# Attention and mixture-of-experts kernel on one Trainium2 core: row maxima over 512 keys in one VectorE instruction, their split in PSUM, a narrower bias

### What does this kernel compute?

```
xn = layernorm(x)
q, k, v = heads(xn @ Wq), heads(xn @ Wk), heads(xn @ Wv);  rope(q), rope(k)
scores = q @ k^T / sqrt(16) + bias[bucket(q_pos - k_pos)]   # 32 buckets
scores = where(causal, scores, -1e9)
s = softmax(scores) @ v @ Wo
logits = xn @ router^T; top 2 of 8 experts, weights renormalized
g = silu(sum over the 2 of  w_e * (silu(gate_e) * up_e) @ down_e)
out = x + s * g
```

### Which lines change?

- For every tile of queries that sees 512 keys or more, the maximum over 512 keys was a TENSOR_REDUCE over the 256 far keys and a fused add-and-maximum over the 256 near ones. It is now one fused add-and-maximum over 512 keys, whose table operand is an all-zero table for the first 256 and the bias table of the head for the last 256. There are 20 such pairs in a unit. `mp` has two columns per row tile in place of three.
- `mr`, the remainder in the split of the maxima, was in SBUF and is now in columns 128 to 255 of the PSUM bank that holds the transposed maxima. TensorE waits for the end of the whole split, and no longer for `mr` alone, before it writes that bank again.
- `add_bias` adds over 240 columns in place of 256 (28 of its 32 calls in a unit; the other four have 128 columns).
- The bias tables are two tensors, [128, 16, 240] and [128, 17, 256], loaded in stage b by two DMAs in each of 16 loop rounds, where it was one DMA in each of 32. GpSimd sets the zero table once.

```diff
+DMAX = 113
+WB = P + DMAX - 1
@@ phase_b, SyncE
+            def tables(h):
+                sp.dma_start(att["bias"][:, bass.ds(h, 1), :]..., skewed[bass.ds(2 * h, 1), :, 0:WB]...)
+                sp.dma_start(att["biasT"][:, bass.ds(h + 1, 1), :]..., skewed[bass.ds(2 * h + 1, 1), :, 0:2 * P]...)
-            with sp.Fori(1, NX // U - 1) as i:
+            with sp.Fori(1, H + 1) as i:
                 for j in range(U):
                     body(i, j)
-                sp.dma_start(att["bias"][:, bass.ds(i - 1, 1), :]..., skewed[bass.ds(i - 1, 1), :, 0:2 * P]...)
+                tables(i - 1)
+            with sp.Fori(H + 1, NX // U - 1) as i:
+                for j in range(U):
+                    body(i, j)
@@ phase_b, GpSimd
+            nc.gpsimd.memset(att["biasT"][:, 0, :], 0.0).then_inc(far_zero, 1)
@@ phase_c
-        mp = sb("mp", [P, G * T, 3])
+        mp = sb("mp", [P, G * T, 2])
-        mr = sb("mr", [G * T, P])
@@ take, TensorE
                 elif it[0] == "mT":
-                    pe.wait_ge(mr_ready, (u + (1 + k)) + 1)
+                    pe.wait_ge(m_ready, (u + (1 + k)) * 3 + 3)
@@ maxi, VectorE
                     wn = min(2 * P, keys)
-                    if keys > wn:
+                    if wn < keys < 4 * P:
                         V.tensor_reduce(out[:, :, 1], bank[:, :, 0:keys - wn], AX.X, ALU.max)
                     else:
                         v.sem_inc(passed, 1)
                     for h in range(per):
+                        e = 1 + (j % NG) * G + h0 + h
+                        if keys == 4 * P:
+                            scores = bank[:, h, :].rearrange("p (z k) -> p z k", z=2)
+                            table = biasT[:, 0:e + 1:e, :]
+                        else:
+                            scores, table = bank[:, h, keys - wn:keys], biasT[:, e, 2 * P - wn:2 * P]
                         ins = V.tensor_tensor_reduce(
-                            out=bank[:, h, keys - wn:keys], in0=bank[:, h, keys - wn:keys],
-                            in1=biasT[:, (j % NG) * G + h0 + h, 2 * P - wn:2 * P],
+                            out=scores, in0=scores, in1=table,
                             scale=1.0, scalar=LOWEST, op0=ALU.add, op1=ALU.max,
                             accum_out=out[:, h, 0:1])
                 else:
-                    ins = V.tensor_reduce(out[:, :, 2], bank, AX.X, ALU.max)
+                    ins = V.tensor_reduce(out[:, :, 1], bank, AX.X, ALU.max)
@@ mT, VectorE
-                src = bank[0:G * T, 0:P]
+                src, mr = bank[0:G * T, 0:P], bank[0:G * T, P:2 * P]
@@ add_bias, VectorE
-                w = min(2 * P, S - kt * P)
+                w = min(WB, S - kt * P)
```

More of the change, by code:

```diff
@@ L497, in phase_b @@
         y_stored = [sem(f"y_stored{n}") for n in range(2)]
+        far_zero = sem("far_zero")
         def fixed(t):
@@ L526, in _ @@
                       .rearrange("n (p r) -> n p r", p=P))
-            assert NX // U - 2 == 2 * H
+            assert NX // U - 2 >= H
+            def tables(h):
+                sp.dma_start(att["bias"][:, bass.ds(h, 1), :].rearrange("p o r -> p (o r)"),
+                             skewed[bass.ds(2 * h, 1), :, 0:WB].rearrange("o p r -> (o p) r")
+                             ).then_inc(att["loaded"], 16)
+                sp.dma_start(att["biasT"][:, bass.ds(h + 1, 1), :].rearrange("p o r -> p (o r)"),
+                             skewed[bass.ds(2 * h + 1, 1), :, 0:2 * P].rearrange("o p r -> (o p) r")
+                             ).then_inc(att["loaded"], 16)
             for j in range(U):
@@ L534, in _ @@
             sp.dma_start(att["xT"][:], xT_dram[0]).then_inc(att["loaded"], 16)
-            with sp.Fori(1, NX // U - 1) as i:
+            with sp.Fori(1, H + 1) as i:
                 for j in range(U):
                     body(i, j)
-                sp.dma_start(att["bias"][:, bass.ds(i - 1, 1), :].rearrange("p o r -> p (o r)"),
-                             skewed[bass.ds(i - 1, 1), :, 0:2 * P].rearrange("o p r -> (o p) r")
-                             ).then_inc(att["loaded"], 16)
+                tables(i - 1)
+            with sp.Fori(H + 1, NX // U - 1) as i:
+                for j in range(U):
+                    body(i, j)
             for j in range(U):
@@ L549, in body @@
                 pool.dma_start(ys[bass.ds(t * P, P), :], y[:, j % 2, :]).then_inc(y_stored[j % 2], 16)
+            nc.gpsimd.memset(att["biasT"][:, 0, :], 0.0).then_inc(far_zero, 1)
             loop(pool, body)
+            pool.wait_ge(far_zero, 1)
             for n in range(2):
@@ L704, in phase_c @@
         ident, wqkv, cos, sin = att["ident"], att["wqkv"], att["cos"], att["sin"]
-        tables = att["bias"][:].rearrange("p (h c) r -> p h c r", c=2)
-        bias, biasT = tables[:, :, 0], tables[:, :, 1]
+        bias, biasT = att["bias"], att["biasT"]
         xT = att["xT"]
@@ L1160, in mT @@
                     v.wait_ge(m_loaded, u * 48)
-                src = bank[0:G * T, 0:P]
+                src, mr = bank[0:G * T, 0:P], bank[0:G * T, P:2 * P]
                 V.tensor_scalar(mpart[0][:], src, -1.0, None, ALU.mult).then_inc(m_ready, 1)
                 v.wait_ge(m_ready, u * 3 + 1)
-                V.scalar_tensor_tensor(out=mr[:], in0=src, scalar=-1.0, in1=mpart[0][:], op0=ALU.mult,
+                V.scalar_tensor_tensor(out=mr, in0=src, scalar=-1.0, in1=mpart[0][:], op0=ALU.mult,
                                        op1=ALU.subtract).then_inc(mr_ready, 1)
                 v.wait_ge(mr_ready, u + 1)
-                V.tensor_copy(mpart[1][:], mr[:]).then_inc(m_ready, 1)
+                V.tensor_copy(mpart[1][:], mr).then_inc(m_ready, 1)
                 v.wait_ge(m_ready, u * 3 + 2)
-                V.tensor_tensor(mpart[2][:], mr[:], mpart[1][:], ALU.subtract).then_inc(m_ready, 1)
+                V.tensor_tensor(mpart[2][:], mr, mpart[1][:], ALU.subtract).then_inc(m_ready, 1)
             def add_bias(u, j, q, kt, h):
                 v.wait_ge(st_full, u * NP + q + 1)
-                w = min(2 * P, S - kt * P)
+                w = min(WB, S - kt * P)
                 V.tensor_tensor(st_ps[q % NS][:, 0:w], st_ps[q % NS][:, 0:w],
@@ L1529, in build @@
                 "sin": [P, T, 2 * G * HD],
-                "bias": [P, 2 * H, 2 * P],
+                "bias": [P, H, WB],
+                "biasT": [P, 1 + H, 2 * P],
                 "xT": [P, KD, S],
@@ L1566, in shape_constants @@
     bucket = np.where(rp < exact, rp, np.minimum(large, NBUCKET - 1))
+    assert (bucket[dist >= DMAX] == NBUCKET - 1).all()
     fone = np.zeros((NBUCKET + 1, NREL), f32)
```

### What does the profiler show before the change?

How to read it: one execution, slowest core, us unless ns; L and a number is a source line. 1 busy time by engine, 2 the same in 40 slices (tenths; PEclk the granted TensorE clock), 3 DMA queues, 4 the chain that set the end, 5 groups by cost and what they waited for, 6 DMA issues and landing times. The chain is left out here.

```text
span 2160.1 us, 42810 instructions
## 1 busy us (share of the span) xinstructions
PE 1805.2 (84%) x10133; PEld 962.3 (45%) x10134; DVE 1617.4 (75%) x5510; ACT 1046.9 (48%) x2563; POOL 920.6 (43%) x985
## 2 busy tenths in 40 slices
PE   3441799999996889989888898899899899988767
PEld 3431466666654344444444444344444444442256
DVE  5664233333337999999999899999899999999545
ACT  1110233333322466656666665666566566656522
POOL 3776111111116445554554555455545545553200
PEclk7555899999996899999999999999999999999989
DMA  5774332332324244343433443353344344333099
GB/s 190 271 259 170 133 96 96 96 100 97 100 78 61 40 89 71 58 88 62 71 70 70 68 83 63 59 97 53 70 81 69 54 87 75 55 70 50 26 307 325
DMA packets 178707, 219.23 MB, mean 101 GB/s; under 512 B 60567, under 2 KB 136602, under 8 KB 176460
## 3 DMA queue, kind: packets, MB, share of 16 engines
q1 hardware_dynamic: 159308, 164.97, 35.4%
q0 software_dynamic: 19200, 51.93, 7.1%
HBM read 95.83 MB, written 76.69 MB: 80 GB/s over the span
## 5 line engine op out<-in xcount | busy, mean ns | idle before, releaser
L1239 ACT ACTIVATE c_prob<-c_ps 128x512 f32<-128x512 f32 (+3 forms) x1536 | 672.3, 497 | 468.0 <-DVE c_ps L1174 460.4
L1043 PE MATMUL c_ps<-c_qst,c_kst 99*128 99x512 bf16 (+3 forms) x1536 | 468.6, 344 | 66.0 <-ACT c_prob L1239 54.7
L1026 PE MATMUL c_ps<-c_kst,c_qst 96*128 96x512 bf16 (+3 forms) x1536 | 434.4, 350 | 33.4 <-issue 15.7
L1174 DVE TENSOR_TENSOR c_ps<-c_ps,att_bias 128x256 f32<-128x256 f32 (+1 forms) x1024 | 401.6, 417 | 57.2 <-PE c_ps L1043 51.8
L1144 DVE CUSTOM_DVE_ANT_0 c_ps<-c_ps,att_bias 128x256 f32<-128x256 f32 (+1 forms) x1024 | 405.6, 411 | 11.2 <-PE c_ps L1026 10.4
L1053 PE MATMUL c_ps<-c_prob,c_vst 128*32 128x512 f32 (+3 forms) x3072 | 333.3, 507 | 49.8 <-ACT c_prob L1239 46.6
L1043 PEld LDWEIGHTS c_ps<-c_qst,c_kst 99*128 99x128 bf16 x1536 | 145.6, 99 | 441.2 <-ACT c_prob L1239 295.6
L1139 DVE TENSOR_REDUCE c_mp<-c_ps 128x1 f32<-128x256 f32 (+1 forms) x768 | 300.6, 391 | 6.7 <-PE c_ps L1026 6.5
L658 DVE SCALAR_TENSOR_TENSOR b_ga<-b_th,b_ps 128x256 f32<-128x256 f32 x136 | 57.3, 421 | 279.5 <-ACT b_th L629 279.5
L574 PE MATMUL b_ps<-ffn_wgu,b_xT 128*128 x544 | 258.6, 598 | 0.9 <-ACT b_xT L622 0.4
L1150 DVE TENSOR_REDUCE c_mp<-c_ps 128x1 f32<-128x384 f32 (+3 forms) x352 | 214.5, 633 | 16.1 <-PE c_ps L1026 16.0
(11 more groups left out here) (139 smaller groups left out, 2235.7 us busy)
## 6 DMA issues: line engine op xcount, KB each, us to landing
c_qst<-c_part SPq DMA_DIRECT2D x192, 128.0 KB, 5.1
c_kst<-c_part SPq DMA_DIRECT2D x192, 128.0 KB, 5.8
b_xt<-queue_x SPq DMA_DIRECT2D x136, 128.0 KB, 2.1
tiles_y<-b_y POOLq DMA_DIRECT2D x136, 128.0 KB, 2.2
a_xb<-in_x SPq DMA_DIRECT2D x8, 1024.0 KB, 6.5
xT<-a_xT SPq DMA_DIRECT2D x8, 1024.0 KB, 12.2
att_xT<-xT SPq DMA_DIRECT2D x8, 1024.0 KB, 7.2
gate<-c_z SPq DMA_DIRECT2D x32, 256.0 KB, 2.7
```

What stands on the lines that cost most here:

```text
L1026: ins = M.matmul(bank[:, c:c + keys], qst[0:KROWS, j % NG, h, qt * P:(qt + 1) * P], kst[0:KROWS, j % NG, h, k0:k0 + keys], start=True, sto ...
L1043: M.matmul(st_ps[q % NS][:, 0:e - c], kst[0:KROWS + MROWS, j, h, kt * P:(kt + 1) * P], qst[0:KROWS + MROWS, j, h, kt * P + c:kt * P + e], ...
L1174: V.tensor_tensor(st_ps[q % NS][:, 0:w], st_ps[q % NS][:, 0:w], bias[:, j * G + h, 0:w], ALU.add).then_inc(biased, 1)
L1239: nc.scalar.activation(prob[:, (kt * G + h) % PS, c:e], st_ps[q % NS][:, 0:e - c], ACT.Exp).then_inc(exped, 1)
```

### What were the times without the change?

| | |
|---|---|
| median of 3 runs | 2161.28 us |
| the profiled execution, its own time | 2161.83 us |
| its span | 2160.1 us |
| TensorE busy | 1805.2 us (84%) |
| VectorE busy | 1617.4 us (75%) |
| ScalarE busy | 1046.9 us (48%) |
| GpSimd busy | 920.6 us (43%) |
| the exp in stage c (L1239), 1536 times | busy 672.3 us, idle before it 468.0 us, 460.4 us of it released by `add_bias` (L1174) |
| `add_bias` (L1174), 1024 times | busy 401.6 us, idle before it 57.2 us |
| stage b, 300 to 500 us | TensorE busy 200.00 of 200.00 us, VectorE 77.75 us |

### What was predicted before the run?

VectorE's instruction list was taken to set the pace of stage c. The split's 37 us and half of the other 54, 27 us, sum to 64: 2161 - 64 = 2097; predicted 2098 us, between 2070 and 2135.

### What happened to the run time?

New time over old: 0.9848, so faster.

The changed kernel takes 2130.52 us (median of 4 runs, 2129.51 to 2133.36); the kernel before, run beside it, 2162.89 us (2161.16 to 2168.73). The ratio is 0.9848, 95% interval 0.9826 to 0.987: 32 us less, half of the 64 that I forecast.

The account below looks back on a forecast made before the run.

Parts of the forecast that it names:

- What VectorE's instructions would take: Stage c, each unit: fused maximum 0.61 us for 0.67, bias adds 0.47 us less, split's last step about 0.28 for 1302 ns.
- Everything waits for VectorE there, so this passes to the end in full: The split with mr in PSUM, in stage c: 1.15 us less in each of 32 units, 37 us in all.
- The other 54 us pass only in part, I take half, 27 us: Fused maximum and narrower bias adds in stage c: 1.7 us a unit, half counted because TensorE is close behind VectorE.
- Stage b unchanged: Stage b is bound by TensorE and the loads of the tables are hidden, so nothing changes there.
- the later release of the PSUM bank free: TensorE's later reuse of the bank of transposed maxima costs nothing once the split is short.
- The slower end: Fused instruction streams its two-part operand slower, 1.3 ns more per added column: about 2280 us; chance of slower 0.05.

### Why the change made the kernel 32 us faster, where 64 were forecast

The main cause of the gain is the split of the maxima with its remainder in PSUM: it ends 1.24 us earlier at the border between two units, where the other engines wait for VectorE. The main reason why the gain was half of the forecast is that the fused maximum and the narrower bias brought 9 us, where I had counted 27: they shorten VectorE's list mostly in a part of the unit in which TensorE is the fuller engine. The five borders at which the loops jump back gained nothing, and TensorE's half clock, which the forecast left out, moved from the border into work. The measured time lies near the slow end of my range of 2070 to 2135 us, and I had not taken its width from any of these: that the range holds the result is partly luck.

**What VectorE's instructions would take: right.** I had forecast 0.61 us for the fused maximum from start to start in place of 0.67, 0.28 us for the last step of the split in place of 1302 ns on average, 0.15 us less for the copy ahead of it, and about 16 ns less for each of the 28 wide bias adds of a unit. In the kernel after they take 0.61 us, 0.28 us, 279 ns in place of 426 for the copy, and 420 ns in place of 437 for the bias add. VectorE's busy time fell from 1617.4 to 1553.0 us.

**The cause of the slow split: it stands behind GpSimd.** I had read only that two operands in SBUF were slow. The trace before shows the companion. In 29 of 32 units the subtraction starts 0.03 us after a GpSimd addition on SBUF tensors, which takes 1.26 us, and itself takes 1.37 us; in the three units where GpSimd runs no elementwise instruction at that moment it takes 0.28. The timeline of the kernel before in a usual unit, and then in the first:

```profile
1259.48 1.26 POOL L1299 TENSOR_TENSOR c_qkf<-c_ra,c_rb 128x512 f32<-128x512 f32 x1
1259.51 1.37 DVE L1169 TENSOR_TENSOR c_mpart<-c_mr,c_mpart 32x128 bf16<-32x128 f32 x1
```

```profile
714.69 0.28 DVE L1169 TENSOR_TENSOR c_mpart<-c_mr,c_mpart 32x128 bf16<-32x128 f32 x1
```

The Trainium skill, "GPSIMD Engine Reference", section "Specifications", says that GpSimd's SBUF interfaces are shared with VectorE and that VectorE instructions with two SBUF inputs contend for them. The trace agrees: with one of the two inputs in PSUM all 32 of these subtractions take 278 ns. The row of the kernel after has their least, median and greatest duration:

```profile
L1186 DVE TENSOR_TENSOR c_mpart<-c_ps,c_mpart x32: 278/278/278, 715.0 to 1983.2; 32x128 bf16<-32x128 f32 x32
```

**"Everything waits for VectorE there, so this passes to the end in full", 37 us: right at most borders, wrong at five, and it missed the clock.** In a plain unit the split ends 1.24 us earlier, and the first wide bias add of the next unit comes 1.7 us earlier (7.49 us after the reduction of the maxima in place of 9.17), since TensorE's transposes there now mostly run at the full clock: in the three plain units of the changed kernel in which the half clock still lies there, it comes 7.70 to 7.95 us after the reduction, in the six without half clock 7.29 to 7.52. With the split in PSUM alone, a plain unit with the half clock at its border, as all had before, takes 40.43 to 40.64 us in place of 41.72, so that nearly all of the 1.2 us passed to the end; a plain unit whose clock stays up takes 39.94 to 40.05 us. But in the 5 units at whose border the loops jump back there was no gain (43.93 and 43.96 us). TensorE, VectorE and ScalarE each stand for about 3 us at their jump, and the split ends inside the stall, 3.5 us after the reduction before and 2.2 us after it now, while TensorE goes on 5.3 us after it in both. Writing out TensorE's loop alone did not change that: the kernel took 2131.12 us, since VectorE's own jump then set the border and the clock took back most of the 4 us that the borders gave.

**The missed step: where TensorE's clock falls, which costs the changed kernel 16 us.** In the kernel before, the stretch at half clock lay at the border in every plain unit, where it made TensorE's eight transposes take 1.91 us in place of 1.04. With the shorter border it moved, in 13 of the 23 plain units of the changed kernel to 9 us or more behind the reduction of the maxima, where TensorE is busy almost without a break. In one such unit 3.5 us there hold 11 matmuls where an undisturbed unit has 17, and the unit takes 40.98 us in place of 39.67. With six extra matmuls a unit that fill TensorE's wait just behind the border, 20 of 23 plain units keep the full clock and the changed kernel takes 2114.24 us, 16 less, although TensorE does more work. The kernel before paid for its half clock too. An estimate, from the units with the split in PSUM alone: with the half clock at the border they take 40.43 to 40.64 us, with none 39.94 to 40.05, about 0.5 us more, and in the 23 plain units of the kernel before that makes about 12 us. So the mean clock rose (0.93 to 0.95 in the same window) while the cost of the half clock went from about 12 to 16 us: its place counts more than its length. Net the clock took about 4 us from the gain, by this estimate. The Trainium skill, "TensorE: Matmul & The Clock Gate", section "A second HAM failure mode: psum-queue depth-cycling", describes a kernel whose short idle times between groups of matmuls made the clock go back and forth between its two levels. This trace agrees in that the longest single idle time of TensorE in the 11 us ahead of that fall is 1.33 us. Why 6 of the 23 units escape the fall stays open.

**"The other 54 us pass only in part, I take half, 27 us": the mis-sized term.** The fused maximum and the narrower bias together brought 9 us, a sixth of the 54: 2155.69 us with them alone (ratio 0.9964, 0.995 to 0.9978), and 8.4 us between the two kernels in which the clock mostly stays up. Of the 1.7 us that they take off VectorE's list in a unit, about 0.26 us reached the end: the part of a plain unit behind the border takes 32.27 us with them alone and 32.53 without. VectorE was the busiest engine over 200 us, but not where most of the fused maxima lie: 13 of the 20 of a unit lie in its last 24 us, and there TensorE was busy for 23.83 of 24.30 us in the kernel before and VectorE for 22.74. Only in the 8.1 us ahead of that, with the other seven, was VectorE the fuller engine (7.85 us against 6.46). The saved time became in good part waiting: the idle time before the bias add, over the whole kernel, rose from 57.2 to 85.8 us.

**Stage b unchanged, and the later release of the PSUM bank free: right.** The first reduction of the maxima starts at 713.0 us before and at 713.3 after, and in the whole changed kernel TensorE waited once for the end of the split, 0.5 us, and its weight load once, 0.9 us.

**The sum.** With the extra matmuls in both kernels, the split in PSUM brings 2164.5 - 2122.7 = 42 us and the fused maximum and the narrower bias 8.4 more, together 50. The falls of the clock in the changed kernel take back 16, which leaves 34 in this set of runs, where the changed kernel was not run again; beside its own runs of the kernel before it gained 32. The 42 contain what the extra matmuls do to the border's clock; they were not tried on the kernel before, so how much of the 42 is theirs was not measured. By the estimate above it is about 12, which leaves 30 for the split itself, where I had counted 37; the five borders with a jump, at 1.24 us each, are 6 of the 7 that are missing. Alone, without the extra matmuls, the split brought 15 us and the other two 9, less together than the 32: with the split alone the clock costs 26 us and not 16.

**The slower end did not come.** I had named a fused instruction that streams its two-part operand more slowly; it takes 707 ns for 512 columns. For one head in 16 the zero table lies next to the head's own, so that the operand is one contiguous block; these 40 instructions take 703 ns, and so the two parts cost next to nothing. They are this group of the kernel after, 600 to 2000 us:

```profile
L1162 DVE CUSTOM_DVE_ANT_0 c_ps<-c_ps,att_biasT 128x512 f32<-128x512 f32 x40 | 28.1, 703 | 0.3 <-PE c_ps L1039 0.3
```

### What carries over to other kernels?

Read the bound from the part of the period in which the edited instruction lies: an engine can be the busiest over 200 us while its instructions in one half of the period are hidden behind another's. Before you count a shorter wait as won, look at where TensorE's granted clock falls before and after; a gap made shorter can move the half clock from waiting into work, and a few matmuls that nobody reads, put where TensorE waits, show what that costs; put them into the kernel before as well, which was not done here. A short VectorE instruction with two SBUF inputs whose median is several times its minimum is worth a look at what GpSimd runs beside it; putting one input into PSUM freed it here.

### What did the runs show of the hardware?

- A VectorE subtraction with two SBUF inputs next to a GpSimd addition took 1.37 us in place of 0.28, and the copy ahead of it, SBUF to SBUF, 1.22 and 1.25 us in the two units in which it met a 1.9 us GpSimd multiplication.
- The jump of a long loop cost three engines about 3 us each with nothing to wait for: TensorE 3.07, VectorE 2.86, ScalarE 2.59 us. They overlap, so taking it from TensorE alone shortened a unit with a jump by only 0.8 us (43.96 to 43.13 us), and the kernel not measurably (2131.12 against 2130.52 us).
- More TensorE work made the kernel faster: 2122.68 us with six extra matmuls a unit against 2149.08 without, in the kernel with the split alone.
